# Values of the first attention with tokens on partitions: eight tiles at the ends of rounds one and five

### What does this kernel compute?

```python
qp = q @ Wq.T                      # q: the normalised x
kv = latent_kv @ Wkv_expand.T      # latent_kv: the context, 256 wide
k, v = jnp.split(kv, 2, axis=-1)
...
scores = jnp.einsum('bhqd,bhkd->bhqk', qh, kh) * inv_sqrt_d
causal = jnp.tril(jnp.ones((sq, sk), dtype=bool))
scores = jnp.where(causal, scores, jnp.finfo(scores.dtype).min)
attn = jax.nn.softmax(scores, axis=-1)
out = jnp.einsum('bhqk,bhkd->bhqd', attn, vh)
...
return out @ Wout.T
```

### Which lines change?

The values are made with the context as the stationary operand and the weights of four blocks (512 columns) as the moving one. A tile is 128 tokens x 512 channels and is copied straight to vnat, one buffer for each of eight token tiles. Eight tiles are made at the end of round one (blocks 0 to 3) and eight at the end of round five (blocks 4 to 7); vT and its transposes go in this attention. The value weights come from wvnat, which was already loaded for a bound of their size; they are now loaded in two halves, the first ahead of x tiles 4 to 7, and transposed and split in the opening and in round three. The keys' product moves from the end of the round to between q(5) and q(6), in front of the next weights. The scan buffers become four instead of six.

```diff
-        SCANS = 6
+        SCANS = 4
...
+            def value_tile(i, s, n):
+
+                for k in range(KC):
+                    for cp, wp in ((0, 0), (0, 1), (1, 0)):
+                        last = nc.tensor.matmul(pj[s][n][:, :], ct[cp][:, k, i * P:(i + 1) * P], vwt[wp][:, k, :, :],
+                                                start=(k == 0 and cp == wp), stop=(k == KC - 1 and cp == 1))
+                last.then_inc(v_full, 1)
...
-            kv_weight_transposes(0)
+            key_weight_transposes(0)
             keep_clock(8)
             wait_norm()
-            project(0, [k_[:, 1] for k_ in kvt], ct, range(KC), KC)
-            project(1, [k_[:, 0] for k_ in kvt], ct, range(KC), KC)
+            project(1, kwt, ct, range(KC), KC)
...
-            project(0, wt[0], xt, range(4), KD, (1,))
+            project(0, wt[0], xt, range(2), KD, (1,))
+            pe.wait_ge(wv_in[0], 16)
+            for k in range(KC):
+                transpose_group(value_weights(0, k))
+            project(0, wt[0], xt, (2, 3, 4, 5), KD, (1,))
             weight_rows_scaled(1)
             weight_group(0)
+            begun = groups_made()
             weight_group(1)
-            project(0, wt[0], xt, range(4, KD), KD, (1,))
+            project(0, wt[0], xt, (6, 7), KD, (1,))
...
             def cross_round(t, u, attend):
 
-                if attend:
-                    pe.wait_ge(k_ready, t)
-                else:
-                    wait_transposed()
-                    pe.wait_ge(k_ready, t)
+                wait_groups(begun)
+                pe.wait_ge(k_ready, t)
+                whole = groups_made()
...
                 q(3)
+                wait_groups(whole)
                 q(4)
...
                 q(5)
+                if t == 3:
+                    pe.wait_ge(wv_in[1], 16)
+                    for k in range(KC):
+                        transpose_group(value_weights(1, k))
+                pe.wait_ge(q_ready, t)
+                if t in (2, NB - 2):
+                    pe.wait_ge(v_ready, BP if t == 2 else 2 * BP)
+                wait_groups(keys_made)
+                project(1 - u, kwt, ct, range(KC), KC)
                 q(6)
                 next_weights(t)
+                made = groups_made()
                 q(7)
                 weight_group(1)
-                kv_products(t, u)
+                if t in (1, NB - 3):
+                    value_tiles(t, u)
+                return made
...
-            def kv_products(t, u):
-                pe.wait_ge(kv_hi, t * 2 + 2)
-                pe.wait_ge(v_ready, t)
-                keys, values = [[k_[:, s] for k_ in kvt] for s in range(2)]
-                project(1 - u, keys, ct, range(KC), KC)
+            def value_tiles(t, u):
+
                 pe.wait_ge(q_ready, t + 1)
-                project(u, values, ct, (0,), KC)
-                value_transposes(0)
-                project(u, values, ct, (1,), KC)
-                value_transposes(1)
+                done = 0 if t == 1 else BP
+                for i in range(BP):
+                    if i >= 2:
+                        pe.wait_ge(v_ready, done + i - 1)
+                    value_tile(i, u, i % 2)
...
                 y0(3, 4)
-                if p == 0:
-                    pe.wait_ge(v_ready, NB)
-                    value_transposes(0)
-                    value_transposes(1)
                 y0(5)
...
             weight_rows_up(1)
+            for k in range(KC):
+                value_weight_high(k)
             row_squares(ctxnat, 0)
             weight_high(1, 0)
             weight_high(1, 1)
```

More of the change, by code:

```diff
@@ L190, in perceiver_layer @@
         vT = at("vT", SCR, [P, T], F32)
-        vnat = at("vnat", SCR + 4096, [P, BP, P], F32)
+        vnat = [at(f"vnat{i}", SCR + 2048 * i if i < 4 else WB + 12288 + 2048 * (i - 4), [P, 4 * P], F32)
+                for i in range(BP)]
         vself = at("vself", SCR + 4096, [P, BP, HD], F32)
@@ L203, in perceiver_layer @@
         wt = [[wboth[:, u, part] for part in range(2)] for u in range(2)]
-        kvnat = at("kvnat", WB + 20480, [P, 2, C], F32)
-        kvt = [at("kvt_hi", WB + 22528, [P, 2, KC, P], F32R), at("kvt_lo", WB + 24576, [P, 2, KC, P], F32R)]
+        knat = at("knat", WB + 20480, [P, C], F32)
+        kwt = [at("kwt_hi", WB + 22528, [P, KC, P], F32R), at("kwt_lo", WB + 24576, [P, KC, P], F32R)]
+        vwt = [at(f"vwt{part}", OT + 57344 + 4096 * part, [P, KC, 4, P], F32R) for part in range(2)]
         ct = [at("ct_hi", CX, [P, KC, T], F32R), at("ct_lo", CX + 8192, [P, KC, T], F32R)]
@@ L236, in perceiver_layer @@
         x_in = [sem(f"x_in{i}") for i in range(TT)]
-        wnat_in, kvnat_in, swnat_in = sem("wnat_in"), sem("kvnat_in"), sem("swnat_in")
+        wnat_in, knat_in, swnat_in = sem("wnat_in"), sem("knat_in"), sem("swnat_in")
         x_spilled = sem("x_spilled")
-        wv_in, rows_done, scan_done = sem("wv_in"), sem("rows_done"), sem("scan_done")
+        wv_in = [sem(f"wv_in{group}") for group in range(2)]
+        rows_done, scan_done = sem("rows_done"), sem("scan_done")
         scan_in = [sem(f"scan_in{u}") for u in range(SCANS)]
@@ L264, in perceiver_layer @@
         row_squared, row_scaled, w_scaled = sem("row_squared"), sem("row_scaled"), sem("w_scaled")
-        kv_hi = sem("kv_hi")
+        kw_hi, vw_hi = sem("kw_hi"), sem("vw_hi")
+        v_full = sem("v_full")
         o_hi = sem("o_hi")
@@ L292, in perceiver_layer @@
         RING = 4
-        PROJECTIONS = 4 * NB + 1
+        PROJECTIONS = 3 * NB + 1
         def made_in(step):
@@ L468, in weight_group, with key_weight_transposes, value_weights @@
                 transpose_group([wnat[:, 4 * g + m, :] for m in range(4)])
[L470 to L474, removed]
+            def key_weight_transposes(t):
+                pe.wait_ge(knat_in, t * 16 + 16)
+                transpose_group([knat[:, m * P:(m + 1) * P] for m in range(KC)])
+            def value_weights(group, k):
+                return [wvnat[:, 4 * group + m, k * P:(k + 1) * P] for m in range(4)]
+            def value_tile(i, s, n):
[4 more added lines that the diff above has]
+                last.then_inc(v_full, 1)
             def scores(p, t):
@@ L508, in values_product @@
                 pe.wait_ge(tr_free[b], banks.used[b].now() - (ahead // 2))
+                if p == 0:
+                    pe.wait_ge(v_ready, BP if t < 4 else 2 * BP)
                 if g == 0:
@@ L515, in values_product @@
                             rows = slice(two * SQ, (two + 1) * SQ)
-                            val = vnat[rows, bp, hh * HD:(hh + 1) * HD] if p == 0 else vself[rows, bp, :]
+                            val = (vnat[bp][rows, t % 4 * P + hh * HD:t % 4 * P + (hh + 1) * HD] if p == 0
+                                   else vself[rows, bp, :])
                             last = nc.tensor.matmul(sc[two][hh * HD:(hh + 1) * HD, bp * SQ:(bp + 1) * SQ], val,
@@ L548, in _ @@
             wait_groups(groups_made())
-            pe.wait_ge(v_ready, 1)
             project(0, wt[0], xt, range(2), KD, (0,))
@@ L560, in _ @@
             wait_groups(tiles)
-            project(0, wt[0], xt, range(4), KD, (1,))
+            project(0, wt[0], xt, range(2), KD, (1,))
[3 more added lines that the diff above has]
+            project(0, wt[0], xt, (2, 3, 4, 5), KD, (1,))
             weight_rows_scaled(1)
             weight_group(0)
+            begun = groups_made()
             weight_group(1)
-            project(0, wt[0], xt, range(4, KD), KD, (1,))
+            project(0, wt[0], xt, (6, 7), KD, (1,))
             def cross_round(t, u, attend):
-                if attend:
-                    pe.wait_ge(k_ready, t)
-                else:
-                    wait_transposed()
-                    pe.wait_ge(k_ready, t)
+                wait_groups(begun)
+                pe.wait_ge(k_ready, t)
+                whole = groups_made()
                 q = lambda k: project(u, wt[u], xt, (k,), KD)
                 q(0)
-                kv_weight_transposes(t)
+                key_weight_transposes(t)
+                keys_made = groups_made()
                 q(1)
@@ L605, in next_weights @@
                 weight_group(0)
-            def kv_products(t, u):
-                pe.wait_ge(kv_hi, t * 2 + 2)
-                pe.wait_ge(v_ready, t)
-                keys, values = [[k_[:, s] for k_ in kvt] for s in range(2)]
-                project(1 - u, keys, ct, range(KC), KC)
-                pe.wait_ge(q_ready, t + 1)
-                project(u, values, ct, (0,), KC)
-                value_transposes(0)
-                project(u, values, ct, (1,), KC)
-                value_transposes(1)
-            cross_round(1, 1, False)
+            def value_tiles(t, u):
+                pe.wait_ge(q_ready, t + 1)
+                done = 0 if t == 1 else BP
[3 more added lines that the diff above has]
+                    value_tile(i, u, i % 2)
+            begun = cross_round(1, 1, False)
```

(68 more changed lines are left out.)

### What does the profiler show before the change?

How to read it: one execution, slowest core, us unless ns; L and a number is a source line. 1 busy time by engine, 2 the same in 40 slices (tenths; PEclk the granted TensorE clock), 3 DMA queues, 4 the chain that set the end, 5 groups by cost and what they waited for, 6 DMA issues and landing times.

```text
span 999.3 us, 20781 instructions
## 1 busy us (share of the span) xinstructions
PE 981.7 (98%) x8826; PEld 699.6 (70%) x8826; DVE 684.4 (68%) x1141; ACT 525.8 (53%) x912; POOL 264.7 (26%) x136
## 2 busy tenths in 40 slices
PE   8799999999999999999999999999999999999998
PEld 7456666688995555588985444444447999999997
DVE  6645455554375799968988999999977664655501
ACT  4687777431133455552237787787887443433410
POOL 2100000000028110101234556557565322222200
PEclk9999999999999999999999999999999999999999
DMA  9345341011210532323325234233336545546331
GB/s 284 138 135 191 118 139 53 22 44 58 65 47 26 156 105 77 85 75 107 106 99 229 96 137 137 98 124 124 108 107 199 181 135 193 180 141 212 135 116 43
DMA packets 67692, 120.63 MB, mean 121 GB/s; under 512 B 5840, under 2 KB 36560, under 8 KB 67472
## 3 DMA queue, kind: packets, MB, share of 16 engines
q1 hardware_dynamic: 67600, 119.30, 36.2%
HBM read 93.85 MB, written 25.17 MB: 119 GB/s over the span
## 4 chain that ended last, share of the span: by engine, by line
PE 88%; DVE 6%; issue 3%; ACT 1%; POOL 1%; DMA 0%; DVEq 0%; SPq 0%; POOLq 0%
PE pj L856 22%; PE pj L805 22%; PE pj L440 21%; PE pj L631 11%; PE tr L407 7%; PE sc L494 2%; PE sc L517 2%; DVE xs L1753 1%; PE sc L427 1%; DVE wb L1704 1%; DVE gsum L1701 1%; POOL xnat L349 1%; DVE stats L1759 1%; DMA xs<-in_x 0%; DVE expo L1716 0%
## 5 line engine op out<-in xcount | busy, mean ns | idle before, releaser
L856 PE MATMUL pj<-ternP,hsplit 128*128 128x256 bf16 x2048 | 228.1, 273 | 0.0
L372 POOL TENSOR_TENSOR wb<-wb,gscale 128x1024 bf16<-128x1024 bf16 x64 | 124.1, 1939 | 372.0 <-DVE wb L1706 372.0
L856 PEld LDWEIGHTS pj<-ternP,hsplit 128*128 128x128 f16 x2048 | 199.2, 98 | 22.6
L631 PE MATMUL pj<-owt,ot_hi 128*128 128x256 f16 x1024 | 169.8, 273 | 0.6 <-DVE xs L1753 0.6
L805 PE MATMUL pj<-xf_lo,ternP 128*128 128x512 f16 x512 | 154.9, 379 | 0.0
L805 PE MATMUL pj<-xf_hi,ternP 128*128 128x512 f16 x512 | 154.9, 379 | 0.0
L440 PE MATMUL pj<-xt_hi,wboth 128*128 128x512 f16 x512 | 146.8, 380 | 3.2 <-DVE xt_lo L1435 2.8
L631 PE MATMUL pj<-owt,ot_lo 128*128 128x256 f16 x512 | 139.6, 273 | 0.0
L1267 ACT ACTIVATE turned<-tr,up 128x128 bf16<-128x128 bf16 x256 | 69.3, 382 | 98.4 <-PE tr L407 98.4
L1701 DVE TENSOR_REDUCE gsum<-wb 128x16 f32<-128x1024 bf16 x64 | 77.6, 1213 | 48.5 <-ACT wb L1252 48.3
L631 PEld LDWEIGHTS pj<-owt,ot_hi 128*128 128x128 f16 x1024 | 99.2, 98 | 12.5 <-issue 0.6
(11 more groups left out here) (171 smaller groups left out, 1366.4 us busy)
## 6 DMA issues: line engine op xcount, KB each, us to landing
wf<-in_L_ffn_W_fc SPq DMA_DIRECT2D x32, 512.0 KB, 4.0
ternary_kept<-turned SPq DMA_DIRECT2D x64, 256.0 KB, 2.0
ternP<-ternary_kept SPq DMA_DIRECT2D x64, 256.0 KB, 2.9
wf<-in_L_ffn_W_proj SPq DMA_DIRECT2D x32, 512.0 KB, 4.8
scan<-in_L_attn_w_qkv SPq DMA_DIRECT2D x9, 512.0 KB, 5.6
xs<-in_x SPq DMA_DIRECT2D x8, 512.0 KB, 10.4
wnat<-in_L_xattn_Wq SPq DMA_DIRECT2D x8, 512.0 KB, 3.3
scan<-in_L_xattn_Wout SPq DMA_DIRECT2D x8, 512.0 KB, 6.3
```

Source lines behind the costliest of these rows:

```text
L372: nc.gpsimd.tensor_tensor(part, part, gscale[u][:, :].unsqueeze(2).to_broadcast([P, GR, GROUP]), ALU.mult).then_inc(tern_ready, 1)
L631: last = nc.tensor.matmul(part, ot[op][:, k, i * P:(i + 1) * P], owt[pair][:, :, wp, k, :], start=(k == 0 and op == wp and i % 2 == 0), st ...
L856: last = nc.tensor.matmul(pj[s][n][:, (i % 2) * WIDE:(i % 2 + 1) * WIDE], hsplit[:, blk, part, i * P:(i + 1) * P], ternP[c // 2 % 2][:, :, ...
```

### What were the times without the change?

| what | value |
|---|---|
| time, median of three | 1001.89 us |
| profiled execution's own time | 1001.27 us |
| its span | 999.3 us |
| TensorE matmul busy | 981.7 us, 98% |
| VectorE, ScalarE, GpSimd busy | 684.4, 525.8, 264.7 us |
| granted TensorE clock, mean | 1.0 of full speed |
| load of a block of Wq into wnat (512 KB), issue to landing, median of eight | 3.3 us |
| TensorE's longest waits from 0 to 200 us | 2.7 us for GpSimd's constants, 1.8 for xt_lo (VectorE), 1.7 for xnat (GpSimd) |

### Did it help?

New time over old: 1.0052, so slower.

The changed kernel took 1007.02 us (median of six runs, 1005.4 to 1008.17), the kernel before, beside it on the same chip, 1001.79 us (six runs, 1001.37 to 1002.19). The ratio is 1.0052, with a 95% interval of 1.0041 to 1.0062: slower by 5.2 us. The profiled execution of the changed kernel took 1008.11 us itself.

What follows compares the result with a forecast made beforehand. TensorE, 98% busy, was taken to bound the changed stage: 1001.9 - 7.0 - 0.4 + 2.7 + 0.2 + 0.7 + 4.0 + 4.4 = 1006.5 us, shaded to 1006.0, range 1000.5 to 1008.5.

Steps and rivals of the forecast that it cites:

- The transposes' worth: In the rounds: removing 64 transposes of vT, 16 groups of four at 0.44 us each, saves 7.0 us.
- 0.2 us of weight transposes: In the full rounds: transposes of value weights return there from the opening and add 0.2 us.
- The value products do not shrink: Value products on TensorE: 96 before, twelve per block of weights, and 16 tiles of six after; no gain.
- The opening gives nothing back: Opening: 2.7 us of value products leave, TensorE waits for GpSimd's tile, only 0.4 us comes off; 2.7 us return in rounds.
- ScalarE's two extra copies: Start of round one: two copies of value weights stand ahead of the row squares on ScalarE, adding 0.7 us.
- The two waits for q: Ends of rounds one and five: value tiles need q's bank before its read-out, 2.0 us each, 4.0 us added.
- The wait for Wout: After round seven: nothing covers the load of the next Wout block, which lands 4.4 us after the last weight group.
- The step that failed is the clock: Whole kernel: granted clock stays at full speed through waits of up to 2.7 us at least; nothing added.
- The slack of the softmax chain: In the rounds, shorter by some 4 us: the softmax chain keeps a microsecond or more of slack.

### Why was the prediction right, and where it was not?

The forecast was 1006.0 us, from a sum of 1006.5, with 1000.5 to 1008.5 as its range and slower as the likeliest outcome; measured were 1007.02 us against 1001.79 before.

**The main cause.** The change took 7.0 us of transposes from TensorE, and with them, and with the value products spread over all rounds, the work that had hidden three chains. TensorE then stood still for 3.7 us in two waits for the read-out of q and 4.1 us for a block of Wout, and behind some of its waits ran at half clock. These 7.8 us of waits and the time at half clock are more than the 7.0 us saved, and 2.7 us of products came out of an opening that gives nothing back for them into rounds where they cost their time: hence 5.2 us slower. With those three waits taken away, by two free banks and one free buffer, the kernel took 998.53 us, 3.4 us less than the kernel before: the transposes' removal is a gain once its cover is replaced. With the waits left and only filled with useless transposes it took 1004.09 us, so 2.9 us of the loss, by the medians, was the clock.

**The transposes' worth** was forecast at 7.0 us, 0.44 us for each of 16 groups. Rounds that neither gain nor lose anything else went from 21.65 to 17.78 us; of those 3.87 us, 2.73 are twelve matmuls moved elsewhere, 0.22 two weight transposes, and 0.9 the two groups. That holds. Beside it the forecast let 0.2 us of weight transposes return into the rounds. That had the wrong sign: the rounds lost fourteen transposes of value weights and got eight, 0.7 us less.

**The value products do not shrink.** Forecast: 96 matmuls before and after at the same pace. The eight tiles of round five took 11.0 us for 48 matmuls, 0.229 us each, against 0.227 before. That holds.

**The opening gives nothing back.** Forecast: taking 2.7 us of products out there brings the tile of x for which TensorE waits forward by 0.4 us only, and ScalarE's two extra copies cost 0.7 us at the start of round one, 0.3 us later in all. With full clock the tile started at 30.89 and 31.03 us, against 31.28, and round one at 46.91 and 47.04 us, against 46.50: 0.4 to 0.5 us later. TensorE stood 1.65 us waiting for ScalarE's scaled weights where the products had been, and fourteen useless transposes added in that place delayed nothing. The two copies put ScalarE's split of the next weights from 44.55 to 45.68 us; round one starts only half of that later, as it now waits for the first half of these weights alone. The mechanism is right. In the profiled execution of the changed kernel round one came 1.25 us later; of that 0.4 us are older than anything that was changed (the 52 transposes at the start of the kernel took 8.53 us in it and 7.44 us in the run with all three waits removed), and 0.3 us are half clock.

**The two waits for q** were forecast at 2.0 us each and were 1.84 us each, 2.1 us from start to start. With the first two tiles in the keys' banks both were gone, and the kernel took 1001.91 us.

**The wait for Wout** was forecast at 4.4 us and was 4.1 us, 4.3 us from start to start, by a load that took 3.3 us. (The forecast's own times, 3.3 us on 192.44, give 195.7 and not 195.9, so 4.2 us.) With the block loaded early the kernel took 1003.91 us. Behind that wait a second one was hidden, 2.3 us for the low part that frees the transposes' banks, so not all of it can be won by the load.

**The step that failed is the clock.** The forecast said that the granted clock shows full speed through waits of up to 2.7 us, and put nothing for it in the sum. It fell in three places of the profiled execution. On the first value tiles it cost 1.6 us (12.8 us for eight tiles, against 11.2 for the later eight, from the first start to the last end), behind the wait for Wout 2.0 us (5.4 us to the first product, against 3.4 us with the gap filled), and in the opening 0.3 us (19.3 us from the first product with Wq to round one, against 19.0 with full clock). Together that is 3.9 us in an execution of 1008.11 us; the filled kernel's profiled execution took 1003.54 us. By the medians it is 2.9 us. The trace before, from which the forecast was made, has waits of 1.7 to 2.7 us in its first 40 us, all at full clock, and none of 4 us; that was too little to put nothing for the clock.

**The slack of the softmax chain**, forecast at a microsecond or more, was not there in two rounds: TensorE waits 0.22 us at 84.78 and 0.26 us at 188.60 for VectorE's sums.

**What made the sum come out all the same.** In part luck: nothing was put for the clock, and smaller gains that nobody had forecast stood against it. Round two won 1.1 us more than its work: before, it was 1.7 us longer than its neighbours, with waits of 0.4 and 0.6 us at the value bounds in it, and now only 0.6. That had not been foreseen, nor had 0.8 us lost in rounds six and seven: in round six the product of probabilities and values takes 1.36 us from start to start, against 1.10 in round five, and in round seven the probabilities' transposes take 0.6 us more than in round five, 0.26 us of it the wait at 188.60. The ledger to the first product with Wout, from the profiled executions: -6.2 (14 groups of transposes) + 2.7 (values moved out of the opening) - 0.7 (weight transposes that went out of the rounds) + 0.5 (later start of round one) + 0.4 (the transposes at the start of the kernel) + 4.2 (waits for q, from start to start) + 4.3 (Wout) + 3.9 (clock) - 1.1 (round two) - 0.6 (two small waits of the kernel before at 198.77 and 201.20, gone) - 0.4 (rest of that stage: 3.4 us with the gap filled against 4.4 before, less these two waits) = 7.0. Measured is 7.8; what is missing is the 0.8 us of rounds six and seven. The two groups of transposes behind that point take the distance to 6.8 us.

### What carries over to other kernels?

Where TensorE is 98% busy, every piece of its work may be the cover of a chain: before it is taken out or gathered elsewhere, read for each place that it leaves which read-out, load or bank comes free last there, from the timestamps of the other engines. A wait can cost more than its length, since the work behind it may run at half clock; fill it, or better, remove it by a bank or buffer that is free at that moment. Work that stands in the shadow of another engine, as in this opening, should stay there: moved into full rounds it costs its whole time.

### What did the hardware show that was not expected?

After a wait of 1.84 us the granted clock fell once and once not in the same execution (0.57 from 66 to 70 us, 1.00 from 152 to 156 us), and with the same wait in round one it did not fall in the execution with only the Wout block moved. In the opening it fell in three profiled executions without the fill (0.58, 0.57 and, from 29 to 36 us, 0.51) and not in a fourth. So the cost is not fixed by the program: the six runs of the changed kernel spread over 2.8 us, those of the kernel before beside them over 0.8 us. The three slowest of the changed kernel have a mean granted clock of 0.993, the two fastest 0.996 and 0.997. In the kernel before, 16 of its 29 later runs have a mean of 1.0 (median 1001.58 us) and 13 of 0.998 (median 1002.23 us), so its clock is not always full either. What decides it from run to run stays open.
